# Layer 1's three adaptive pieces as one batch: one copy, three turns in a row

## The chip, the cores and the metric

The kernel runs on all 8 cores of one Trainium2 chip. Every core runs the same program on its own 8 of the 64 sequences; the cores exchange nothing. The time is that of the slowest core, in microseconds on the device. Each core has TensorE (PE, matmuls), VectorE (DVE), ScalarE (ACT), GpSimd (POOL) and SyncE (SP, which issues all transfers here).

## The reference, cut to what matters

Two transformer layers run over x of 64 x 64 x 256 (16 heads of 16, an MLP of 1024). What scales, shifts and gates each block is worked out from a condition vector per sequence. Layer 0 uses `cond @ W.T + b` for a scale and a shift; layer 1 uses one product for six such vectors:

```python
c6 = jax.nn.silu(c) @ Wc + bc                    # Wc: 256 x 1536
sh_msa, sc_msa, g_msa, sh_mlp, sc_mlp, g_mlp = jnp.split(c6, 6, axis=-1)
xm = _modulate(_ln(x), sh_msa, sc_msa)           # ln(x) * (1 + scale) + shift
...                                              # attention on xm gives y
x = x + g_msa[:, None, :] * (y @ Wo + bo)
xm2 = _modulate(_ln(x), sh_mlp, sc_mlp)
h = jax.nn.gelu(xm2 @ W1 + b1, approximate=False)
x = x + g_mlp[:, None, :] * (h @ W2 + b2)
```

## The kernel before, in words

A core's 8 sequences of 64 tokens form two streams, A and B, of 256 tokens each. A stream in a layer is a unit: A0, B0 (layer 0), A1, B1 (layer 1). Each engine has one program, and the order of its calls is written out by hand: one long list per engine, in which the units are interleaved. Semaphores tie the engines together; an engine runs its list strictly in order. So a call that waits holds up everything behind it in its engine's list.

The condition weights come in pieces of 256 x 512: `ada1` and `ada2` for layer 0, and `c0`, `c1`, `c2` for the three thirds of layer 1's product. `ada1` is multiplied early in another way. The four others (the list `LATER`) go through these steps:

- PE, `adaptive(name)`, L443: 16 matmuls. Four 32-row groups of the memory bank `b_mlp` (columns 0 to 127) receive the four 128-column chunks of the product; the lhs is the condition (for layer 1 its silu), padded to 32 rows.
- DVE, `take_rows(name)`, L830: copies these 128 columns into the tile `ada_rows`.
- PE, `turn_rows(name)`, L467: one transpose of `ada_rows` into columns 128 to 255 of `b_mlp`.
- DVE, `adaptive(name)`, L850: adds the bias column by column to the transposed chunks, into `adapt`; its semaphore is `ada_read`. Each next piece waits on PE for the `ada_read` of the one before, since all share the same two quarters of the bank.
- DVE, `take_gate(name)`, L840, for c1 and c2: two additions that put gate rows with their bias into `gate_rows`. These go to DRAM and come back spread over all rows later.

`b_mlp` also holds the values of unit B0 (`values(B0)`; ACT copies them into `vpairs`, L742) and later the MLP's output (L645, L654). The values of A0 lie in another bank. So c0 waits for `vpairs_done` of B0; ada2 waits only for the read of `ada1`'s scale.

The calls around them: `scores` (L570) multiplies queries with keys, `maxima` (L920) and `shifted` (L927) on DVE subtract the maxima, ACT takes the exponential (L727), PE turns the probabilities (`turn_probs`, L577), ACT copies them (L733), PE multiplies with the values (`weighted`, L589), DVE normalises (`take_y`: a reciprocal, L935, and a product, L938), PE turns y (`turn_y`, L414). `turn_normed` (L414) turns the layer-normed rows (`xn`, L884), `times_scale` (L897) and `plus_shift` (L904) modulate them, ACT rounds them (`norm_hi`, L701) and DVE keeps the rest (`norm_lo`, L908). `hidden` (L403, L407) is the first MLP product. POOL splits layer 0's and layer 1's weights (L1023) in the meantime.

Of the kernel before, what the change touches and what calls it, by code (L numbers as in the profile page):

```python
# [111 lines left out]
def build(nc, x, consts_in, mask, pieces, rows, out):  # L112
    ctx = ExitStack()
    with ctx:
# [39 lines left out]
        ada_rows = sb("ada_rows", [P, P])  # L154
# [236 lines left out]
        def _(pe):  # L391
# [53 lines left out]
            def adaptive(name):  # L445

                pe.wait_ge(s[f"in_{name}"], 16)
                n = LATER.index(name)
                if name == "ada2":
                    pe.wait_ge(s["const_in"], 16)  # L450

                    pe.wait_ge(s["scale_read"], 1)
                else:
                    pe.wait_ge(s["silu"], 1)

                    await_unit(pe, "vpairs_done", B0, per=2, k=2)
                    pe.wait_ge(s["ada_read"], n)
                cc = cond if name == "ada2" else silu_cond
                w = by_half(staged(name))
                for k in range(C):  # L460
                    for j in range(4):
                        mm = pe.matmul(b_mlp[j * ROWS_EACH:(j + 1) * ROWS_EACH, 0:P], cc[:, k, :],
                                       w[:, k, j * P:(j + 1) * P], start=(k == 0), stop=(k == C - 1),
                                       tile_position=(0, j * ROWS_EACH))
                mm.then_inc(s["ada_mm"], 1)

            def turn_rows(name):  # L467
                pe.wait_ge(s["ada_taken"], LATER.index(name) + 1)
                pe.transpose(b_mlp[:, P:2 * P], ada_rows[:, :], ident[:, :]).then_inc(s["ada_turned"], 1)
# [199 lines left out]
            hidden(3, A0); mlp_out_hi(0, A0); mlp_out_hi(1, A0); mlp_out_hi(2, A0); turn_normed(1, B0)  # L669
            mlp_out_hi(3, A0); mlp_out_lo(A0); hidden(0, B0); hidden(1, B0); hidden(2, B0); turn_normed(0, A1)  # L670
            hidden(3, B0); mlp_out_hi(0, B0); mlp_out_hi(1, B0); keys(A1); queries(A1); values(A1); scores(0, A1)
            mlp_out_hi(2, B0); scores(1, A1); mlp_out_hi(3, B0); mlp_out_lo(B0); turn_probs(0, 0, A1)
# [120 lines left out]
        def _(dve):  # L793
# [36 lines left out]
            def take_rows(name):  # L830
                n = LATER.index(name)
                dve.wait_ge(s["ada_mm"], n + 1)

                if n:
                    dve.wait_ge(s["ada_turned"], n)
                if name == "c2":
                    dve.wait_ge(s["gate_set"], C)
                dve.tensor_copy(ada_rows[:, :], b_mlp[:, 0:P]).then_inc(s["ada_taken"], 1)

            def take_gate(name):  # L840
                dve.wait_ge(s["ada_taken"], LATER.index(name) + 1)
                dve.wait_ge(s["rows_in"], 16)
                w = list(GATE_CHUNK).index(name)
                for j in range(C):
                    at = (GATE_CHUNK[name] + j) * ROWS_EACH
                    dve.tensor_tensor(gate_rows[at:at + B, w, :], ada_rows[at:at + B, :],
# [144 lines left out]
            residual(0, B0); stats(1, B0); variance(1, B0); normed(1, B0); hidden_lo(3, A0); times_scale(1, B0)  # L991
            plus_shift(1, B0); norm_lo(1, B0); residual(1, A0); stats(0, A1); variance(0, A1); normed(0, A1)
            take_gate("c2"); hidden_lo(1, B0); times_scale(0, A1); plus_shift(0, A1); norm_lo(0, A1); hidden_lo(3, B0)
            key_heads(A1); maxima(0, A1); shifted(0, 0, A1); shifted(0, 1, A1); maxima(1, A1); shifted(1, 0, A1)
            shifted(1, 1, A1); residual(1, B0); stats(0, B1); variance(0, B1); normed(0, B1); take_y(0, A1)
            take_y(1, A1); times_scale(0, B1); plus_shift(0, B1); norm_lo(0, B1); gated(0, A1); residual(0, A1)
            stats(1, A1); variance(1, A1); normed(1, A1); key_heads(B1); times_scale(1, A1); plus_shift(1, A1)
            maxima(0, B1); norm_lo(1, A1); shifted(0, 0, B1); shifted(0, 1, B1); maxima(1, B1); shifted(1, 0, B1)
            shifted(1, 1, B1); take_y(0, B1); take_y(1, B1); gated(0, B1); residual(0, B1); stats(1, B1)
            hidden_lo(1, A1); variance(1, B1); normed(1, B1); hidden_lo(3, A1); times_scale(1, B1); plus_shift(1, B1)  # L1000
            norm_lo(1, B1); gated(1, A1); hidden_lo(1, B1); hidden_lo(3, B1); gated_last(0); residual_last(0)
            gated_last(1); residual_last(1)
# [151 lines left out]
```

## Time and profile before

| | us |
|---|---|
| runs before: median (lowest to highest of 3) | 137.19 (136.62 to 138.08) |
| the profiled execution's own time | 136.77 |
| its span, slowest core (core 7) | 135.0 |
| spans of the 8 cores | 132.0 to 135.0 |
| busy PE / DVE / ACT / POOL on that core | 121.9 / 82.4 / 79.6 / 64.2 |

The span goes from the first to the last instruction of the core; the execution's own time has 1.77 us around it. Busy time of matmuls includes their pipelined tails, which overlap with the next one: what a group of matmuls costs PE is seen from the start of the next group. The granted clock is a share of TensorE's full 2.4 GHz. A time in square brackets in a row is a hole of the engine ahead of that instruction, with what ended it.

### The profile page before, as it was taken

What the parts mean: (1) busy time and instruction counts of PE and PEld (TensorE: products, weight loads), DVE (VectorE), ACT (ScalarE), POOL (GpSimd) and SP (SyncE); (2) the same over time, 40 slices, a digit from 0 to 9 for tenths busy, and PEclk for the clock granted to TensorE, in tenths of its full rate; (3) what the DMA queues carried; (4) which work ended last, traced back from release to release, by engine and by line L of the source; (5) the groups of instructions that cost most, each with busy time, mean ns of one, the idle gap of its engine ahead of it and who ended that gap; (6) DMA issues with size and microseconds to landing.
All of it is one profiled execution on the core that took longest, in us unless ns stands there. A gap on an engine that the chain in (4) does not pass through costs nothing.

```text
span 135.0 us, 3246 instructions; the slowest of 8 cores (132.0 to 135.0 us)
## 1 busy us (share of the span) xinstructions
PE 121.9 (90%) x1252; PEld 105.4 (78%) x1252; DVE 82.4 (61%) x170; ACT 79.6 (59%) x146; POOL 64.2 (48%) x94
## 2 busy tenths in 40 slices
PE   7948999989976899999989999889789989999990
PEld 6847775779635689989979879769668869899990
DVE  0605738907299891777794689778788228760223
ACT  3000339998736999624738697454649994418800
POOL 4200200891279669060814993630139836507590
PEclk9997799999999999999999999999999999999999
DMA  5699899997000004000000143101100000004002
GB/s 120 153 274 353 292 372 251 333 318 285 17 2 5 0 7 149 6 0 5 2 0 0 18 147 127 33 0 43 37 5 0 0 5 2 0 0 153 7 0 78
DMA packets 5511, 12.15 MB, mean 90 GB/s; under 512 B 600, under 2 KB 2936, under 8 KB 5496
## 3 DMA queue, kind: packets, MB, share of 16 engines
q1 hardware_dynamic: 5496, 11.94, 27.9%
q8 instruction: 10, 0.16, 0.5%
q14 instruction: 5, 0.04, 0.1%
HBM read 11.40 MB, written 0.54 MB: 88 GB/s over the span
## 4 chain that ended last, share of the span: by engine, by line
PE 20%; issue 15%; POOL 14%; DVE 4%; ACT 3%; DVEq 0%; POOLq 0%; ACTq 0%
POOL htlo L1063 4%; PE b_hid L403 4%; POOL w11lo L1023 3%; POOL w21lo L1023 3%; PE b_mlp L645 2%; PE b_mlp L654 2%; PE b_hid L407 2%; PE b_att L577 2%; PE b_att L403 2%; PE b_turn L604 1%; PE b_att L528 1%; PE b_att L645 1%; DVE xn L884 1%; POOL part L1055 1%; ACT L764 1%
## 5 line engine op out<-in xcount | busy, mean ns | idle before, releaser
L764 ACT ACTIVATE hid<-b_hid,consts 128x256 f32<-128x256 f32 x32 | 13.4, 471 | 7.0 <-PE b_hid L407 6.5
L1063 POOL TENSOR_TENSOR htlo<-hid,hthi 128x256 fp32r<-128x256 f32 x16 | 12.0, 769 | 9.9 <-ACT hthi L770 9.9
L708 ACT ACTIVATE kt<-b_att,consts 128x256 f32<-128x256 f32 x6 | 2.5, 471 | 16.3 <-PE b_att L395 13.7
L980 DVE TENSOR_TENSOR htlo<-hid,hthi 128x512 fp32r<-128x512 f32 x8 | 5.6, 701 | 10.4 <-ACT hthi L770 10.4
L727 ACT ACTIVATE prob<-prob 128x512 f32<-128x512 f32 x16 | 9.5, 627 | 4.1 <-DVE prob L927 4.1
L920 DVE TENSOR_REDUCE top<-b_att 128x16 f32<-128x1024 f32 x8 | 9.8, 1219 | 1.8 <-PE b_att L570 1.6
L927 DVE TENSOR_TENSOR prob<-b_att,top 128x512 f32<-128x512 f32 x16 | 10.3, 685 | 0.1
L770 ACT ACTIVATE hthi<-hid 128x512 fp32r<-128x512 f32 x16 | 10.0, 632 | 0.4
L577 PE MATMUL b_att<-consts,prob 128*128 128x128 f32 x64 | 9.1, 281 | 1.2 <-ACT prob L727 1.2
L733 ACT ACTIVATE probt<-b_att 128x512 f32<-128x512 f32 x16 | 8.9, 600 | 1.7 <-PE b_att L577 1.2
L1023 POOL TENSOR_TENSOR w10lo<-stage,w10hi 128x256 fp32r<-128x256 f32 x8 | 5.6, 722 | 8.1 <-ACT w10hi L687 8.1
L577 PEld LDWEIGHTS b_att<-consts,prob 128*128 128x128 f32 x64 | 6.8, 140 | 3.3 <-ACT prob L727 2.9
L570 PE MATMUL b_att<-kheads,qt 64*64 64x256 f32 x128 | 8.5, 387 | 0.7 <-ACT qt L722 0.7
L589 PEld LDWEIGHTS b_att<-vpairs,probt 128*64 128x64 f32 x256 | 7.9, 138 | 1.2 <-issue 1.2
L1023 POOL TENSOR_TENSOR w21lo<-ring,w21hi 128x256 fp32r<-128x256 f32 x8 | 6.5, 836 | 5.0 <-ACT w21hi L687 5.0
L403 PE MATMUL b_hid<-nrm1hi,w10hi 128*128 128x256 f32 x32 | 8.8, 296 | 0.0
L589 PE MATMUL b_att<-vpairs,probt 128*64 128x34 f32 x256 | 8.3, 225 | 0.5 <-ACT probt L733 0.4
L403 PE MATMUL b_hid<-nrm1hi,w11hi 128*128 128x256 f32 x32 | 8.7, 293 | 0.0
L403 PE MATMUL b_hid<-nrm1hi,w10lo 128*128 128x256 f32 x32 | 8.3, 282 | 0.0
L403 PE MATMUL b_hid<-nrm1hi,w11lo 128*128 128x256 f32 x32 | 8.3, 281 | 0.0
L604 PE MATMUL b_turn<-wvo,ytf 128*128 128x256 f32 x32 | 7.8, 387 | 0.4 <-ACT ytf L750 0.2
L1023 POOL TENSOR_TENSOR w20lo<-stage,w20hi 128x256 fp32r<-128x256 f32 x8 | 5.7, 730 | 5.2 <-ACT w20hi L687 5.2
(160 smaller groups left out, 351.5 us busy)
## 6 DMA issues: line engine op xcount, KB each, us to landing
stage<-in_pieces SPq DMA_DIRECT2D x8, 512.0 KB, 11.3
ring<-in_pieces SPq DMA_DIRECT2D x5, 512.0 KB, 18.5
wvo<-in_pieces SPq DMA_DIRECT2D x2, 512.0 KB, 13.9
gate<-gates_dram SPq DMA_DIRECT2D x8, 128.0 KB, 2.8
row<-in_rows SPq DMA_DIRECT2D x1, 640.0 KB, 13.9
stage<-in_pieces SPq DMA_DIRECT2D x2, 256.0 KB, 7.1
wqk<-in_pieces SPq DMA_DIRECT2D x2, 256.0 KB, 7.4
xinA<-in_x SPq DMA_DIRECT2D x1, 256.0 KB, 2.8
```

What stands on the lines that cost most here:

```text
L403: pe.matmul(o, lhs(k, a), rhs(k, b), start=(k == 0 and weight == 0), stop=False)
L577: mm = pe.transpose(att(t, r)[:, q * P:(q + 1) * P], prob[:, t, r, 2 * q:2 * q + 2, :].rearrange("p h k -> p (h k)"), ident[:, :])
L589: mm = pe.matmul(att(t, 0)[64 * j:64 * j + 64, pair * PAIR:(pair + 1) * PAIR], probt[:, t, r, q, 64 * j:64 * j + 64], vpairs[:, 2 * t + j, ...
L604: mm = pe.matmul(b_turn[:, t * H:(t + 1) * H], ytf[:, k, t * P:(t + 1) * P], whole[f"vo{u.layer}"][:, k, H:2 * H], start=(t == 0 and k == ...
L727: act.activation(prob[:, t, r], prob[:, t, r], ACT.Exp, scale=SCORE_SCALE[u.layer])\
L733: act.activation(probt[:, t, r], att(t, r).rearrange("p (q n) -> p q n", q=4), ACT.Copy)\
L764: act.activation(hid[:, jp % 2, e, :], b_hid[jp % 2][:, e * G:(e + 1) * G], ACT.Gelu, bias=c_(f"b1{u.layer}", 2 * jp + e)).then_inc(s["h_f ...
L770: act.activation(ht[0][:, 2 * jp:2 * jp + 2, :], hid[:, jp % 2], ACT.Copy).then_inc(s["h_hi"], 1)
L920: dve.tensor_reduce(top[:, t, :, :].rearrange("p r h -> p (r h)"), b_att[t][:, :].rearrange("p (h k) -> p h k", k=S), AX.X, ALU.max)\
L927: dve.tensor_tensor(prob[:, t, r], att(t, r).rearrange("p (h k) -> p h k", k=S), top[:, t, r, :].unsqueeze(2).broadcast_to([P, RH, S]), AL ...
L1023: op = pool.tensor_tensor(lo[:, at], staged(name)[:, at], raw(hi)[:, at], ALU.subtract)
L1063: op = pool.tensor_tensor(ht[1][:, j, :], hid[:, jp % 2, e], raw(ht[0][:, j, :]), ALU.subtract)
```

## The change

The three pieces of layer 1 become a batch. PE multiplies c0, c1 and c2 one behind the other (48 matmuls) into three quarters of `b_mlp`, in one place of its list (behind the second turn of B0's probabilities) where there were three places. DVE copies the three quarters with one instruction (128 x 384) into `ada_rows`, which has three parts now. PE transposes the three parts one behind the other back into the same quarters, and DVE adds the biases of all three in a row. ada2 keeps its own calls, but is turned back into the first quarter, and its matmuls get a wait for `vpairs_done` of A0. On DVE the calls move: no copy or bias of c0 and c1 between B0's maxima and shifts, the one copy behind the last `shifted` of B0, and the three biases and c1's gates behind `norm_lo(1, A0)`, ahead of B0's two `take_y`. Waits that counted pieces (`ada_mm`, `ada_taken`, `ada_turned`) count ada2 and the batch. ACT's, POOL's and SP's lists are unchanged.

```diff
-        ada_rows = sb("ada_rows", [P, P])
+        ada_rows = sb("ada_rows", [P, 3, P])
...
             elif EARLY[at] in LATER:
-                eng.wait_ge(s["ada_mm"], LATER.index(EARLY[at]) + 1)
+                eng.wait_ge(s["ada_mm"], 1 if EARLY[at] == LATER[0] else 2)
...
-            def adaptive(name):
-
-                pe.wait_ge(s[f"in_{name}"], 16)
-                n = LATER.index(name)
-                if name == "ada2":
-                    pe.wait_ge(s["const_in"], 16)
-
-                    pe.wait_ge(s["scale_read"], 1)
-                else:
-                    pe.wait_ge(s["silu"], 1)
-
-                    await_unit(pe, "vpairs_done", B0, per=2, k=2)
-                    pe.wait_ge(s["ada_read"], n)
-                cc = cond if name == "ada2" else silu_cond
+            def adaptive_products(name, cc, o):
+
                 w = by_half(staged(name))
                 for k in range(C):
                     for j in range(4):
-                        mm = pe.matmul(b_mlp[j * ROWS_EACH:(j + 1) * ROWS_EACH, 0:P], cc[:, k, :],
+                        mm = pe.matmul(o[j * ROWS_EACH:(j + 1) * ROWS_EACH, :], cc[:, k, :],
                                        w[:, k, j * P:(j + 1) * P], start=(k == 0), stop=(k == C - 1),
                                        tile_position=(0, j * ROWS_EACH))
+                return mm
+
+            def adaptive_second():
+
+                pe.wait_ge(s["in_ada2"], 16)
+                pe.wait_ge(s["const_in"], 16)
+                pe.wait_ge(s["scale_read"], 1)
+                await_unit(pe, "vpairs_done", A0, per=2, k=2)
+                adaptive_products("ada2", cond, b_mlp[:, 0:P]).then_inc(s["ada_mm"], 1)
+
+            def adaptive_rest():
+
+                pe.wait_ge(s["silu"], 1)
+                await_unit(pe, "vpairs_done", B0, per=2, k=2)
+                pe.wait_ge(s["ada_read"], 1)
+                for n, name in enumerate(LATER[1:]):
+                    pe.wait_ge(s[f"in_{name}"], 16)
+                    mm = adaptive_products(name, silu_cond, b_mlp[:, n * P:(n + 1) * P])
                 mm.then_inc(s["ada_mm"], 1)
 
-            def turn_rows(name):
-                pe.wait_ge(s["ada_taken"], LATER.index(name) + 1)
-                pe.transpose(b_mlp[:, P:2 * P], ada_rows[:, :], ident[:, :]).then_inc(s["ada_turned"], 1)
+            def turn_second():
+                pe.wait_ge(s["ada_taken"], 1)
+                pe.transpose(b_mlp[:, 0:P], ada_rows[:, 0, :], ident[:, :]).then_inc(s["ada_turned"], 1)
+
+            def turn_rest():
+                pe.wait_ge(s["ada_taken"], 2)
+                for n in range(3):
+                    mm = pe.transpose(b_mlp[:, n * P:(n + 1) * P], ada_rows[:, n, :], ident[:, :])
+                mm.then_inc(s["ada_turned"], 1)
...
-            queries(A0); mask_product(0, A0); turn_normed(0, B0); adaptive("ada2"); scores(0, A0); mask_product(1, A0)
+            queries(A0); mask_product(0, A0); turn_normed(0, B0); adaptive_second(); scores(0, A0); mask_product(1, A0)
             scores(1, A0); keys(B0); queries(B0); turn_probs(0, 0, A0); turn_probs(0, 1, A0); turn_probs(1, 0, A0)
-            turn_probs(1, 1, A0); turn_rows("ada2"); weighted(0, A0); weighted(1, A0); turn_y(0, A0); values(B0)
+            turn_probs(1, 1, A0); turn_second(); weighted(0, A0); weighted(1, A0); turn_y(0, A0); values(B0)
             turn_y(1, A0); attention_out(0, A0); attention_out(1, A0); mask_product(0, B0); scores(0, B0)
-            adaptive("c0"); mask_product(1, B0); scores(1, B0); turn_probs(0, 0, B0); turn_normed(1, A0)
-            turn_rows("c0"); turn_probs(0, 1, B0); adaptive("c1"); turn_probs(1, 0, B0); turn_rows("c1")
-            turn_probs(1, 1, B0); weighted(0, B0); weighted(1, B0); hidden(0, A0); adaptive("c2"); turn_y(0, B0)
-            turn_y(1, B0); hidden(1, A0); hidden(2, A0); turn_rows("c2"); attention_out(0, B0); attention_out(1, B0)
...
+            mask_product(1, B0); scores(1, B0); turn_probs(0, 0, B0); turn_normed(1, A0); turn_probs(0, 1, B0)
+            adaptive_rest(); turn_probs(1, 0, B0); turn_rest(); turn_probs(1, 1, B0); weighted(0, B0); weighted(1, B0)
+            hidden(0, A0); turn_y(0, B0); turn_y(1, B0); hidden(1, A0); hidden(2, A0); attention_out(0, B0)
...
-            def take_rows(name):
-                n = LATER.index(name)
-                dve.wait_ge(s["ada_mm"], n + 1)
-
-                if n:
-                    dve.wait_ge(s["ada_turned"], n)
-                if name == "c2":
-                    dve.wait_ge(s["gate_set"], C)
-                dve.tensor_copy(ada_rows[:, :], b_mlp[:, 0:P]).then_inc(s["ada_taken"], 1)
+            def rows_second():
+                dve.wait_ge(s["ada_mm"], 1)
+                dve.tensor_copy(ada_rows[:, 0, :], b_mlp[:, 0:P]).then_inc(s["ada_taken"], 1)
+
+            def rows_rest():
+                dve.wait_ge(s["ada_mm"], 2)
+                dve.wait_ge(s["ada_turned"], 1)
+                dve.tensor_copy(ada_rows[:, :, :].rearrange("p n q -> p (n q)"), b_mlp[:, 0:3 * P])\
+                   .then_inc(s["ada_taken"], 1)
...
-            times_scale(0, B0); take_rows("ada2"); plus_shift(0, B0); maxima(0, A0); shifted(0, 0, A0); maxima(1, A0)
+            times_scale(0, B0); rows_second(); plus_shift(0, B0); maxima(0, A0); shifted(0, 0, A0); maxima(1, A0)
             shifted(0, 1, A0); shifted(1, 0, A0); shifted(1, 1, A0); take_y(0, A0); adaptive("ada2"); take_y(1, A0)
-            key_heads(B0); residual(0, A0); stats(1, A0); variance(1, A0); maxima(0, B0); take_rows("c0")
-            shifted(0, 0, B0); shifted(0, 1, B0); normed(1, A0); maxima(1, B0); adaptive("c0"); shifted(1, 0, B0)
-            shifted(1, 1, B0); take_rows("c1"); times_scale(1, A0); plus_shift(1, A0); norm_lo(1, A0); adaptive("c1")
-            take_y(0, B0); take_y(1, B0); take_gate("c1"); take_rows("c2"); hidden_lo(1, A0); adaptive("c2")
...
+            key_heads(B0); residual(0, A0); stats(1, A0); variance(1, A0); maxima(0, B0); shifted(0, 0, B0)
+            shifted(0, 1, B0); normed(1, A0); maxima(1, B0); shifted(1, 0, B0); shifted(1, 1, B0); rows_rest()
+            times_scale(1, A0); plus_shift(1, A0); norm_lo(1, A0); adaptive("c0"); adaptive("c1"); adaptive("c2")
+            take_gate("c1"); take_y(0, B0); take_y(1, B0); hidden_lo(1, A0); residual(0, B0); stats(1, B0)
...
```

## Rows read from the trace of the kernel before

**Rows 1.** Stretches, core 7: length, busy us and count by engine, PE's granted clock, DMA.
```profile
37.00:46.00 9.00, 6.46 (x92) 4.01 (x84) 8.86 (x19) 5.39 (x10) 8.10 (x12) 1.00 0.01 3
46.00:60.00 14.00, 13.77 (x166) 12.99 (x167) 8.53 (x21) 11.00 (x22) 7.99 (x12) 1.00 0.13 39
```

**Rows 2.** PE in order of time, 20 to 32 us: start, length, what.
```profile
20.37 0.65 PE L462 MATMUL b_mlp<-stage,consts 128*32 128x128 f32 x16
...
27.00 2.22 PE L577 MATMUL b_att<-consts,prob 128*128 128x128 f32 x16
...
29.76 2.11 PE L589 MATMUL b_att<-vpairs,probt 128*64 128x34 f32 x64 [0.43 <-ACT probt L733]
```

**Rows 3.** ACT in order of time, 20 to 31 us.
```profile
20.30 1.24 ACT L742 ACTIVATE vpairs<-b_att 64x512 f32<-64x512 f32 x2
...
26.32 2.19 ACT L727 ACTIVATE prob<-prob 128x512 f32<-128x512 f32 x4
28.53 2.06 ACT L733 ACTIVATE probt<-b_att 128x512 f32<-128x512 f32 x4
```

**Rows 4.** DVE in order of time, near 25 us.
```profile
25.11 1.88 DVE L927 TENSOR_TENSOR prob<-b_att,top 128x512 f32<-128x512 f32 x3
```

**Rows 5.** PE in order of time, 43 to 56 us.
```profile
43.53 0.64 PE L462 MATMUL b_mlp<-stage,silu_cond 128*32 128x128 f32 x16
...
45.91 2.06 PE L589 MATMUL b_att<-vpairs,probt 128*64 128x34 f32 x64
...
49.52 0.64 PE L462 MATMUL b_mlp<-stage,silu_cond 128*32 128x128 f32 x16
50.10 0.66 PE L414 MATMUL b_att<-consts,yn 128*128 128x128 f32 x4
...
53.44 0.27 PE L469 MATMUL b_mlp<-consts,ada_rows 128*128 128x128 f32 x1
53.55 1.89 PE L604 MATMUL b_turn<-wvo,ytf 128*128 128x256 f32 x8
```

**Rows 6.** DVE in order of time, 40 to 69 us.
```profile
40.86 1.29 DVE L884 TENSOR_SCALAR xn<-xresA,moments1A,rstd1A 128x256 f32<-128x256 f32 x2
...
44.52 0.28 DVE L838 COPY ada_rows<-b_mlp 128x128 f32<-128x128 f32 x1
...
45.44 1.30 DVE L904 TENSOR_TENSOR mod1A<-mod1A,adapt 128x512 f32<-128x512 f32 x1
47.43 0.69 DVE L908 TENSOR_TENSOR nrm1lo<-mod1A,nrm1hi 128x512 fp32r<-128x512 f32 x1 [0.69 <-ACT nrm1hi L701]
...
48.12 0.25 DVE L935 RECIPROCAL inv<-b_att 128x16 f32<-128x16 f32 x1
...
49.37 1.36 DVE L846 TENSOR_TENSOR gate_rows<-ada_rows,row 8x128 f32<-8x128 f32 x2
...
68.23 0.60 DVE L846 TENSOR_TENSOR gate_rows<-ada_rows,row 8x128 f32<-8x128 f32 x2
```

**Rows 7.** POOL in order of time, 40 to 52 us.
```profile
40.54 1.46 POOL L1023 TENSOR_TENSOR w20lo<-stage,w20hi 128x256 fp32r<-128x256 f32 x2
...
43.39 2.79 POOL L1023 TENSOR_TENSOR w20lo<-stage,w20hi 128x256 fp32r<-128x256 f32 x4
48.42 2.90 POOL L1023 TENSOR_TENSOR wqk1lo<-ring,wqk1hi 128x256 fp32r<-128x256 f32 x4 [2.24 <-ACT wqk1hi L687]
```

**Rows 8.** ACT in order of time, near 47 us.
```profile
46.77 0.63 ACT L701 ACTIVATE nrm1hi<-mod1A 128x512 fp32r<-128x512 f32 x1 [0.15 <-DVE mod1A L904]
```

**Rows 9.** The first keys on core 7: PE in order of time.
```profile
8.72 1.06 PE L429 MATMUL b_mlp<-consts,stage 128*128 128x8 f32 x8 [1.88 <-DMA stage<-in_pieces]
...
12.21 3.50 PE L395 MATMUL b_att<-mod0A,wqk 128*128 128x256 f32 x8 [0.39 <-DVE mod0A L904]
```

**Rows 10.** The first keys on core 0: PE in order of time.
```profile
11.08 1.97 PE L395 MATMUL b_att<-mod0A,wqk 128*128 128x256 f32 x8 [0.38 <-DVE mod0A L904]
```

**Rows 11.** A stretch of core 7, columns as in rows 1.
```profile
12.00:15.00 3.00, 2.79 (x7) 2.28 (x8) 1.73 (x8) 0.00 (x0) 0.00 (x0) 0.50 0.97 342
```

More of the change, by code:

```diff
@@ L669, in _ @@
[L669 to L672, printed above, removed]
+            mask_product(1, B0); scores(1, B0); turn_probs(0, 0, B0); turn_normed(1, A0); turn_probs(0, 1, B0)
@@ new lines, in _ @@
+            adaptive_rest(); turn_probs(1, 0, B0); turn_rest(); turn_probs(1, 1, B0); weighted(0, B0); weighted(1, B0)
+            hidden(0, A0); turn_y(0, B0); turn_y(1, B0); hidden(1, A0); hidden(2, A0); attention_out(0, B0)
+            attention_out(1, B0); hidden(3, A0); mlp_out_hi(0, A0); mlp_out_hi(1, A0); mlp_out_hi(2, A0)
+            turn_normed(1, B0); mlp_out_hi(3, A0); mlp_out_lo(A0); hidden(0, B0); hidden(1, B0); hidden(2, B0)
+            turn_normed(0, A1); hidden(3, B0); mlp_out_hi(0, B0); mlp_out_hi(1, B0); keys(A1); queries(A1); values(A1)
@@ L673, in _ @@
+            scores(0, A1); mlp_out_hi(2, B0); scores(1, A1); mlp_out_hi(3, B0); mlp_out_lo(B0); turn_probs(0, 0, A1)
             turn_probs(0, 1, A1); turn_probs(1, 0, A1); turn_probs(1, 1, A1); weighted(0, A1); weighted(1, A1)
@@ L845, in take_gate @@
                     at = (GATE_CHUNK[name] + j) * ROWS_EACH
-                    dve.tensor_tensor(gate_rows[at:at + B, w, :], ada_rows[at:at + B, :],
+                    dve.tensor_tensor(gate_rows[at:at + B, w, :], ada_rows[at:at + B, LATER.index(name) - 1, :],
                                       row[at:at + B, ROWS.index(f"bg{w}"), j * P:(j + 1) * P], ALU.add)\
@@ L851, in adaptive @@
                 n = LATER.index(name)
-                dve.wait_ge(s["ada_turned"], n + 1)
+                dve.wait_ge(s["ada_turned"], 2 if n else 1)
                 dve.wait_ge(s["one_added"], 2)
                 first, number = FEATURE_CHUNKS[name]
-                values_ = b_mlp[:, P:2 * P].rearrange("p (j b) -> p j b", j=4)[:, first:first + number, 0:B]
+                at = max(n - 1, 0) * P
+                values_ = b_mlp[:, at:at + P].rearrange("p (j b) -> p j b", j=4)[:, first:first + number, 0:B]
                 take_chunks(values_, name, first, number).then_inc(s["ada_read"], 1)
@@ L988, in _ @@
-            shifted(0, 0, B0); shifted(0, 1, B0); normed(1, A0); maxima(1, B0); adaptive("c0"); shifted(1, 0, B0)
-            shifted(1, 1, B0); take_rows("c1"); times_scale(1, A0); plus_shift(1, A0); norm_lo(1, A0); adaptive("c1")
-            take_y(0, B0); take_y(1, B0); take_gate("c1"); take_rows("c2"); hidden_lo(1, A0); adaptive("c2")
-            residual(0, B0); stats(1, B0); variance(1, B0); normed(1, B0); hidden_lo(3, A0); times_scale(1, B0)
-            plus_shift(1, B0); norm_lo(1, B0); residual(1, A0); stats(0, A1); variance(0, A1); normed(0, A1)
@@ L993, in _ @@
[L993 to L1002, printed above, removed]
+            key_heads(B0); residual(0, A0); stats(1, A0); variance(1, A0); maxima(0, B0); shifted(0, 0, B0)
@@ new lines, in _ @@
+            shifted(0, 1, B0); normed(1, A0); maxima(1, B0); shifted(1, 0, B0); shifted(1, 1, B0); rows_rest()
+            times_scale(1, A0); plus_shift(1, A0); norm_lo(1, A0); adaptive("c0"); adaptive("c1"); adaptive("c2")
+            take_gate("c1"); take_y(0, B0); take_y(1, B0); hidden_lo(1, A0); residual(0, B0); stats(1, B0)
+            variance(1, B0); normed(1, B0); hidden_lo(3, A0); times_scale(1, B0); plus_shift(1, B0); norm_lo(1, B0)
+            residual(1, A0); stats(0, A1); variance(0, A1); normed(0, A1); take_gate("c2"); hidden_lo(1, B0)
@@ new lines, in _ @@
+            times_scale(0, A1); plus_shift(0, A1); norm_lo(0, A1); hidden_lo(3, B0); key_heads(A1); maxima(0, A1)
+            shifted(0, 0, A1); shifted(0, 1, A1); maxima(1, A1); shifted(1, 0, A1); shifted(1, 1, A1); residual(1, B0)
+            stats(0, B1); variance(0, B1); normed(0, B1); take_y(0, A1); take_y(1, A1); times_scale(0, B1)
+            plus_shift(0, B1); norm_lo(0, B1); gated(0, A1); residual(0, A1); stats(1, A1); variance(1, A1)
+            normed(1, A1); key_heads(B1); times_scale(1, A1); plus_shift(1, A1); maxima(0, B1); norm_lo(1, A1)
@@ L1004, in _ @@
+            shifted(0, 0, B1); shifted(0, 1, B1); maxima(1, B1); shifted(1, 0, B1); shifted(1, 1, B1); take_y(0, B1)
+            take_y(1, B1); gated(0, B1); residual(0, B1); stats(1, B1); hidden_lo(1, A1); variance(1, B1)
+            normed(1, B1); hidden_lo(3, A1); times_scale(1, B1); plus_shift(1, B1); norm_lo(1, B1); gated(1, A1)
+            hidden_lo(1, B1); hidden_lo(3, B1); gated_last(0); residual_last(0); gated_last(1); residual_last(1)
         @block.gpsimd
```

2 lines of the change are left out of this document (1 added, 1 removed).

## The prediction

> **What bounds the kernel now.** I read the table of stretches first, then each engine's order of time around the edited calls. From 46 to 60 us TensorE (PE) is busy 13.77 of 14 us, and work that leaves or enters that stretch moves the end one for one [rows 1]. From 37 to 46 us the stretch looks different: PE 6.46 of 9 us, VectorE (DVE) 8.86 [rows 1]. There DVE sets the pace, and PE has holes of 2.5 us in all, one of them ahead of the piece c0, which waits for the copy of stream B's values. Behind 60 us PE's holes are short, and what ends them (statistics, inverse roots, the normalised rows) starts from PE's own products. I know no work there with a time of its own, so I carry a delay at 55 us to the end in full. All loads that matter have landed: the adaptive pieces stand ahead of layer 1's weights in the queue, and c0 did not wait for one.
>
> **First part: the new wait of ada2.** The pieces' code is now shared, but the piece of layer 0 (ada2) also gets a wait that it did not have: for both copies of stream A's values (vpairs). Before, its 16 products began at 20.37 us behind nothing late [rows 2], and stream A's scores right behind them. ScalarE's two copies run from 20.30 for 1.24, to 21.54 [rows 3]. PE executes in order, so ada2 starts at about 21.65, with 0.1 for the release: 1.3 us later. Queued behind it on PE are the first scores, the second mask product and scores, keys and queries of B, and the turns of the probabilities; on DVE the copy of ada2's rows, plus_shift of B and the first maxima wait for it.
>
> How much survives? DVE's maxima and shifts have nothing to hide behind: the three shifts that began at 25.11 and ended at 26.99 [rows 4] end at 28.3. ScalarE had slack: its four exponentials run from 26.32 to 28.51 [rows 3], the last beginning near 27.9. It now begins when its shift is there, at 28.35, and the four probability copies begin about 0.45 later. PE's turns begin at 28.3 instead of 27.00, take the same 2.06, and with the turn of ada2's row end near 30.45. The weighted sums began at 29.76 after a hole of 0.43 [rows 2], and the two copies they need now end at about 30.2. So weighted starts near 30.45: 0.7 late. The hole and ScalarE's slack take up 0.6 of the 1.3. Bounds: 0.55 if the release costs nothing and the queue closes up, 0.85 if the release takes 0.15 more. I take 0.7. From there on every step to 37 us is PE's chain, and the shift stays. Below I give times without it and add it at the end.
>
> **Second part: what leaves 37 to 46 us.** c0's 16 products, its wait, its copy (0.28 [rows 6]), its turn and its chunk go. That makes the second scores 1.3 us earlier, but worth nothing: the maximum they feed stands in DVE's order behind the normalised rows. Those rows take 1.29 for two [rows 6] while GpSimd (POOL) runs a pair of 0.73 us subtractions beside them [rows 7]; they end at 42.15, just behind that pair (42.00). If DVE reaches them 0.2 earlier they most likely end where they did. Range 0 to 0.2; I take 0.
>
> **Third part: the batch.** It now stands behind the second turn of probabilities. c1 stood there at 43.53 [rows 5]; without c0's turn (0.11) and the wait for c0's chunk it begins near 43.3. A piece holds PE for 0.58 (49.52 to 50.10) [rows 5], so three hold it 1.74, to 45.05. The copy of three quarters starts only behind the last product, at 45.15. A 128-column copy takes 0.28 [rows 6], a 512-column operation out of the same memory 0.63 (1.88 for three) [rows 4]; for 384 columns I estimate 0.55. So it ends at 45.7. PE has by then done the third turn of probabilities (about 0.55), waits about 0.1, turns three rows (0.11 each, 53.44 to 53.55) [rows 5] and reaches the last probabilities at 46.1, weighted at 46.7 instead of 45.91 [rows 5]: 0.8 late.
>
> The Trainium skill ("VectorE: DVE Perf Modes", Rules for kernel authors) advises to minimise the number of DVE instructions. By it one copy instead of three would be a gain of about 0.3 us, from the 0.28 row. I book nothing, as the one copy waits for the last of 48 products and PE's next probabilities wait behind its turns.
>
> ScalarE's last probability copy (0.55 at the pace of four in 2.06 [rows 3]) now begins at 46.75, and the rounding of the modulated rows behind it (46.77 to 47.40 before) [rows 8] ends at about 47.95: 0.55 late. DVE's own multiply and add can't be earlier than before in effect: its add took 1.30, where the subtraction of the same size behind it took 0.69 [rows 6], and ended 0.56 behind POOL's last w20 quarter (46.18) [rows 7]; now it begins behind that quarter, takes 0.69 and ends near 47.0. It no longer decides.
>
> **Fourth part: DVE's order behind it.** Before: norm_lo at 47.43, one chunk, the two y, then c1's gates at 49.37 [rows 6]. Now: norm_lo at 47.98, three chunks (0.1 each), the gates, then the two y. The gates thus stand in front of y. They took 1.36 for two at 49.37, beside POOL's qk1 quarters (48.42 for 2.90), and 0.60 at 68.23 with POOL idle [rows 6, 7]. POOL's quarters begin 1.0 behind the rounding, so near 48.95, and the gates near 48.85: they meet. Bounds 0.6 and 1.4; I take 1.1: one free, one held up.
>
> The Trainium skill ("SBUF — State Buffer", SBUF: two separate sides) says that a DVE operation with two SBUF inputs and a GpSimd one exclude each other for a whole instruction. The two gate rows agree with it; by it the second gate waits for one quarter of 0.73, which gives about the same 1.1.
>
> So the first reciprocal starts at 49.95 instead of 48.12 [rows 6]; from there the two y took 1.25 (the gates follow at 49.37) and the last result 0.1 more, so y is whole at 51.3. PE ends hidden(0) at 49.52 + 0.77 = 50.3 and used to turn y at once (50.10, after c2) [rows 5]; now it waits for y, turns the second at 51.35 and begins hidden(1) at 51.55 instead of 50.5: 1.05 late. c2's products were left out on the way (their 0.58 is in that sum), and its turn (0.11) goes before attention_out, which stood at 53.55 [rows 5]. Net at attention_out: 0.95 late. Bounds: 0.2 (gates 0.6, rounding late by only 0.25, hidden(0) as computed) and 1.45 (gates 1.4, rounding 0.1 later still).
>
> c1 and c2 have no other user nearby: layer 1 wants the chunks behind 68 us only, c2's gates stay where they are (68.23) [rows 6], and the transfer of the gates follows those. SP's and POOL's orders are not touched, and the new counts of ada_mm release ScalarE's late splits earlier than they are reached.
>
> **Sum.** 0.7 + 0.95 = 1.65 us. Against the profiled execution, 136.77 us (span 135.0 and 1.77 around it): 138.4. The median of the runs is 137.19, 0.4 above; I give 137.19 + 1.65 = 138.8. Bounds 0.75 to 2.3, so 137.9 to 139.5.
>
> **The rivals.**
> 1. *Only the first wait is left (+0.9, 138.1; chance 0.25).* The gates run free of POOL, or the rounding is hardly late, so y comes at about 50.6 and only 0.2 remains of the late part. For it: gates and quarters meet within 0.1 us, and an order the other way costs little. Against: three chunks, gates and a later rounding all stand ahead of y.
> 2. *Faster (136.5; 0.05).* c2's 0.58 and its turn's 0.11 leave the stretch in which PE never waits: 0.69 less. It decides if y is whole before PE has finished hidden(0) and if the wait of ada2 is absorbed before 37 us. Against: PE's only hole on that way is 0.43 [rows 2], and y would have to be whole at 50.3.
> 3. *The clock falls in the new hole (140.3; 0.07).* On core 7 the granted clock was 0.50, the lower of the two levels (1.2 of 2.4 GHz), while the first keys ran [rows 11]: 3.50 us, where core 0 needed 1.97 [rows 9, 10]. Core 7 had waited 1.88 us for a load shortly before [rows 9]. The new hole of 1.2 us is not much shorter. The price would be 1.5 us, the difference of those rows. Against: the holes between 37 and 46 us add up to 2.5 us, at a granted clock of 1.00 [rows 1].
> 4. The forecast, both delays: 138.8; 0.63, its own range 138.3 to 139.5.
>
> **How the numbers follow.** A measurement here tells a change from none at about 1%, 1.4 us. The forecast lies over that line with about 0.53 of its 0.63, the clock's 0.07 too: slower 0.60. Rival 1, most of rival 2 and the rest of the forecast lie within: 0.38. Faster by over 1% (under 135.8) needs more than all that is taken out of PE's full stretch: 0.02. The range runs from rival 1's lower end to the upper bound, with 0.3 on each side for the spread of a median (the three runs differ by 1.46): 137.6 to 139.8. The clock, the faster case and a little of the edges stay out, under 2 in 10.
>
> **What would show it.** Right: ada2's products at about 1.2 us behind the queries with a hole ended by vpairs; weighted of A 0.7 late; a batch of 48 products in a row, one copy of 0.5 to 0.6; the turns of y waiting on DVE's yn, behind gates of 0.3 and 0.7. Wrong: ada2 still directly behind the turned rows of B, or the first weighted sums on time (then 0.7 goes); y ready when hidden(0) ends (then the late part goes); or a later hole of PE that shrinks by what was lost, so that the end does not move as attention_out did.

## The result, and the profile after

The changed kernel took 139.15 us (median of 4 runs, 138.46 to 140.23); its ratio to the kernel before is 1.016, 95% interval [1.009, 1.023], so it is some 2.2 us slower. The forecast was 138.8. The direction and the range held, but that it came so near is in part luck: 1.4 us of the loss came from something that the forecast had argued away, and the terms of its sum were together 0.7 us too large.

Steps are compared on cores whose first keys took 1.97 us [rows 10]; on others, as core 7 before, these ran at the lower clock and took 3.50 [rows 9], and everything behind them lies later by that. I count from the start of the first keys. Of the changed kernel's profiled execution (140.23 us) I read core 2; two lines of the list of spans and mean clocks, its own and that of the slowest core:

```profile
core 2: 134.5 us, clock 0.987
core 6: 138.4 us, clock 0.963
```

Core 0 before, whose first keys began at 11.08 [rows 10], is the partner (span 132.3 us). Its PE in order of time:

```profile
27.09 2.11 PE L589 MATMUL b_att<-vpairs,probt 128*64 128x34 f32 x64 [0.44 <-ACT probt L733]
...
35.76 0.72 PE L462 MATMUL b_mlp<-stage,silu_cond 128*32 128x128 f32 x16 [0.73 <-ACT vpairs L742]
...
38.39 0.66 PE L577 MATMUL b_att<-consts,prob 128*128 128x128 f32 x4 [0.57 <-ACT prob L727]
39.53 0.66 PE L414 MATMUL b_turn<-consts,xn 128*128 128x128 f32 x4 [0.49 <-DVE xn L884]
...
42.06 0.66 PE L577 MATMUL b_att<-consts,prob 128*128 128x128 f32 x4 [0.56 <-ACT prob L727]
...
43.24 2.06 PE L589 MATMUL b_att<-vpairs,probt 128*64 128x34 f32 x64
```

The changed kernel, core 2, PE in order of time (start, length, what, hole ahead); these rows answer to rows 2 and 5:

```profile
10.99 1.97 PE L395 MATMUL b_att<-mod0A,wqk 128*128 128x256 f32 x8 [0.38 <-DVE mod0A L916]
...
18.92 0.65 PE L450 MATMUL b_mlp<-stage,consts 128*32 128x128 f32 x16 [1.24 <-ACT vpairs L753]
...
27.45 2.11 PE L601 MATMUL b_att<-vpairs,probt 128*64 128x34 f32 x64
...
38.68 0.66 PE L589 MATMUL b_att<-consts,prob 128*128 128x128 f32 x4 [1.95 <-ACT prob L738]
39.88 1.12 PE L414 MATMUL b_turn<-consts,xn 128*128 128x128 f32 x4 [0.55 <-DVE xn L896]
40.79 1.06 PE L589 MATMUL b_att<-consts,prob 128*128 128x128 f32 x4
41.78 2.03 PE L450 MATMUL b_mlp<-stage,silu_cond 128*32 128x128 f32 x48
...
44.50 0.55 PE L480 MATMUL b_mlp<-consts,ada_rows 128*128 128x128 f32 x3
...
45.41 2.06 PE L601 MATMUL b_att<-vpairs,probt 128*64 128x34 f32 x64
...
49.37 0.44 PE L414 MATMUL b_att<-consts,yn 128*128 128x128 f32 x2 [0.28 <-DVE yn L950]
49.99 0.44 PE L414 MATMUL b_att<-consts,yn 128*128 128x128 f32 x2 [0.18 <-DVE yn L950]
```

Two things stand out. The new hole of ada2 is there, 1.24 us, ended by vpairs. And on core 2 between 36.6 and 38.7 PE now has one hole of 1.95 us, where before c0's products and the mask and scores behind them lay between a hole of 0.73 and one of 0.57. Behind it the four turns of the normalised rows hold 1.12 us instead of 0.66, and the batch 2.03. The table of stretches of the same core shows why (columns as in rows 1: length; busy time and count of PE, weight loads, DVE, ACT and POOL; granted clock; DMA's share and GB/s):

```profile
36.00:39.00 3.00, 1.05 (x19) 0.53 (x12) 2.97 (x5) 1.00 (x2) 2.81 (x5) 1.00 0.14 59
39.00:42.00 3.00, 2.45 (x17) 1.87 (x17) 2.96 (x5) 0.93 (x3) 3.00 (x5) 0.58 0.02 5
42.00:45.00 3.00, 2.90 (x57) 2.40 (x50) 1.40 (x3) 2.09 (x4) 1.85 (x3) 0.85 0.00 0
45.00:48.00 3.00, 3.00 (x74) 2.79 (x73) 2.03 (x8) 2.51 (x5) 0.34 (x1) 1.00 0.03 8
```

On core 2 the granted clock fell to its lower level (0.50, 1.2 GHz) shortly after the hole and came back during the batch. It fell and came back on all 8 cores, at times between 38 and 48 us, behind the same hole of 1.95. In none of the four timed executions had any core a mean clock above 0.987, which is core 2's; before, six of the eight had 0.995 or more. Before, no core left 1.00 from 36 to 50 us; core 0:

```profile
39.00:42.00 3.00, 1.89 (x26) 1.37 (x25) 3.00 (x6) 1.82 (x4) 3.00 (x5) 1.00 0.02 5
```

DVE of the changed kernel, core 2, in order of time, answers to rows 6:

```profile
43.89 0.56 DVE L848 COPY ada_rows<-b_mlp 128x384 f32<-128x384 f32 x1 [1.60 <-PE b_mlp L450]
...
45.08 0.69 DVE L916 TENSOR_TENSOR mod1A<-mod1A,adapt 128x512 f32<-128x512 f32 x1
46.67 0.69 DVE L920 TENSOR_TENSOR nrm1lo<-mod1A,nrm1hi 128x512 fp32r<-128x512 f32 x1 [0.90 <-ACT nrm1hi L712]
47.28 0.34 DVE L825 TENSOR_TENSOR adapt<-b_mlp,consts 128x32 f32<-128x32 f32 x3
47.54 1.02 DVE L857 TENSOR_TENSOR gate_rows<-ada_rows,row 8x128 f32<-8x128 f32 x2
48.60 0.26 DVE L947 RECIPROCAL inv<-b_att 128x16 f32<-128x16 f32 x1
```

Three chunks and the gates stand ahead of the first reciprocal, as forecast. POOL's quarters begin just behind the first gate:

```profile
47.66 2.87 POOL L1034 TENSOR_TENSOR wqk1lo<-ring,wqk1hi 128x256 fp32r<-128x256 f32 x4 [3.81 <-ACT wqk1hi L698]
```

Where the time went, in us from the first keys (wA and wB are the weighted sums of A and B, "out" is B's attention_out, "end" the core's last instruction):

| | ada2 | wA | batch: start, length | wB | out | end |
|---|---|---|---|---|---|---|
| before, core 0 | | 16.01 | c0 at 24.68 | 32.16 | 39.80 | 121.2 |
| after, core 2 | 7.93 | 16.46 | 30.79, 2.03 | 34.42 | 42.12 | 123.5 |
| later by | | 0.45 | | 2.26 | 2.32 | 2.3 |

So on this core nearly the whole loss exists at wB; behind it almost nothing is added or given back. On the four other cores whose first keys took 1.97, wB lies between 34.23 and 34.57.

### The profile page after: what moved, and what is told of

Same layout as the page of the kernel before. It is cut to its first block, busy times and chain, and to the rows that moved or that the text cites. A ratio compares the mean times of both kernels' runs of the same rounds, so it can differ in the third digit from the quotient of the medians.

```text
span 138.4 us, 3239 instructions; the slowest of 8 cores (134.5 to 138.4 us)
## 1 busy us (share of the span) xinstructions
PE 125.5 (91%) x1252; PEld 108.1 (78%) x1252; DVE 81.7 (59%) x168; ACT 79.6 (58%) x146; POOL 64.2 (46%) x94
## 4 chain that ended last, share of the span: by engine, by line
PE 19%; issue 14%; POOL 13%; DVE 4%; ACT 3%; DVEq 0%; POOLq 0%; ACTq 0%
POOL htlo L1074 4%; PE b_hid L403 3%; POOL w11lo L1034 3%; POOL w21lo L1034 3%; PE b_mlp L666 2%; PE b_mlp L657 2%; PE b_hid L407 2%; PE b_att L589 2%; PE b_att L403 2%; PE b_turn L616 1%; PE b_att L657 1%; PE b_att L540 1%; DVE xn L896 1%; POOL part L1066 1%; ACT L775 1%
## 5 line engine op out<-in xcount | busy, mean ns | idle before, releaser
L421 PE MATMUL b_att<-warm 128*64 128x256 bf16 x40 | 8.2, 394 | 0.9 <-POOL warm L1019 0.9
```

## The experiments

Edits are against the changed kernel unless another is named. Matmuls called filler multiply a tile of zeros, the one that the kernel's warm-up uses, into a bank that is free there; nothing reads them. Times of steps as in the table above, on cores whose first keys took 1.97 us. "Fell" counts, of 8 cores in the profiled execution, those whose granted clock went to 0.50 somewhere from 36 to 50 us; the others held. The ratios are to runs of the kernel before on the same chip.

| | ratio of times, 95% | fell | wA | wB | out | end |
|---|---|---|---|---|---|---|
| kernel before | | 0 | 16.01 | 32.16 | 39.80 | 121.2 |
| changed kernel | 1.016 [1.009, 1.023] | 8 | 16.46 | 34.42 | 42.12 | 123.5 |
| no wait of ada2: cores that held | 1.016 [1.010, 1.022] | 6 | 16.01 | 32.58 | 40.28 | 121.6 |
| the same: core 2, fell | | | 16.01 | 33.89 | 41.58 | 123.1 |
| filler in the holes | 1.006 [1.001, 1.011] | 0 | 16.46 | 33.04 | 40.72 | 122.2 |
| half the filler: cores that held | one run | 2 | 16.46 | 33.03 | 40.73 | 122.2 |
| kernel before with the wait | 1.010 [1.003, 1.018] | 0 | 16.46 | 32.61 | 40.25 | not read |
| y ahead of chunks and gates: core 1, fell | 1.015 [0.998, 1.032] | 8 | 16.46 | 34.08 | 41.01 | 122.5 |
| batch in the hole: cores that held | 1.006 [1.000, 1.012] | 3 | 16.46 | 32.78 | 40.56 | 122.05 |
| all together | 0.995 [0.991, 0.999] | 0 | 16.01 | 32.33 | 39.36 | 120.8 |
| all together, rows late | 0.994 [0.990, 0.999] | 0 | 16.02 | 32.17 | 39.43 | 120.8 |
| the same, no filler: cores that held | 1.015 [1.000, 1.030] | 1 | 16.01 | 32.17 | 39.43 | 120.9 |

**The wait of ada2 taken away.** A0's values lie in another bank, so nothing needs it.

```diff
-                await_unit(pe, "vpairs_done", A0, per=2, k=2)
```

> The changed kernel without the new wait of ada2. Both theories: ada2's products follow the turned rows of B at once, the 1.24 us hole goes, the first weighted sums come 0.45 us earlier relative to the first keys (1.3 of the wait, 0.85 of it absorbed), and the span of a core with an undisturbed start falls by 0.45 us (134.5 to about 134.05). The clock of the batch stays as in the changed kernel (0.50 for some 3.4 us). If the wait were absorbed later on, nothing would move.

In the profiled execution of this run the matmuls took about twice their length from start to end (the first keys 3.89 us, span 229.9), so it shows nothing of the change; a second run of the same edit follows. Three other timings, 137.8 to 138.75, gave 1.011 [0.998, 1.023].

> The changed kernel without the new wait of ada2, once more. Counted from the first keys of a core: first weighted sums at 16.0 instead of 16.46, the second attention_out at 41.7 instead of 42.15 (0.45 earlier), the clock of the batch still falling to 0.50 on every core. If the 0.45 is absorbed further on, attention_out stays at 42.1.

ada2 began at 6.62 and wA at 16.01, as before the change: the wait costs 0.45 at wA. The timings (1.016) don't resolve 0.45 us. The run gave something better: two outcomes of one kernel. Core 1, in order of time, and a stretch:

```profile
10.95 1.97 PE L395 MATMUL b_att<-mod0A,wqk 128*128 128x256 f32 x8 [0.38 <-DVE mod0A L915]
...
38.20 0.66 PE L588 MATMUL b_att<-consts,prob 128*128 128x128 f32 x4 [1.95 <-ACT prob L737]
...
40.42 1.52 PE L450 MATMUL b_mlp<-stage,silu_cond 128*32 128x128 f32 x48
...
43.53 2.06 PE L600 MATMUL b_att<-vpairs,probt 128*64 128x34 f32 x64
...
39.00:42.00 3.00, 2.60 (x57) 2.19 (x58) 2.77 (x4) 1.84 (x4) 3.00 (x6) 1.00 0.02 5
```

Core 2 of the same execution, first keys at 11.59:

```profile
38.83 0.66 PE L588 MATMUL b_att<-consts,prob 128*128 128x128 f32 x4 [1.95 <-ACT prob L737]
...
41.93 1.94 PE L450 MATMUL b_mlp<-stage,silu_cond 128*32 128x128 f32 x48
...
45.48 2.06 PE L600 MATMUL b_att<-vpairs,probt 128*64 128x34 f32 x64
...
39.00:42.00 3.00, 2.45 (x16) 1.88 (x19) 2.96 (x5) 0.97 (x2) 3.00 (x6) 0.57 0.02 5
```

The holes are the same to the hundredth (1.95 and 0.55), the clock is not, and wB differs by 33.89 - 32.58 = 1.31. On the three other cores with undisturbed first keys that fell, the difference was 1.21, 1.73 and 2.69.

**The holes filled.** Nothing of the kernel's own work moves.

```diff
-            mask_product(1, B0); scores(1, B0); turn_probs(0, 0, B0); turn_normed(1, A0); turn_probs(0, 1, B0)
-            adaptive_rest(); turn_probs(1, 0, B0); turn_rest(); turn_probs(1, 1, B0); weighted(0, B0); weighted(1, B0)
+            mask_product(1, B0); scores(1, B0); filler(14); turn_probs(0, 0, B0); filler(4); turn_normed(1, A0)
+            turn_probs(0, 1, B0); adaptive_rest(); turn_probs(1, 0, B0); turn_rest(); turn_probs(1, 1, B0); weighted(0, B0); weighted(1, B0)
```

> The changed kernel with 14 + 4 idle products (warm tile times itself, into a bank that is free there) in the two holes ahead of the batch; nothing waits for them. Clock theory: the granted clock stays 1.00 from 38 to 48 us, the 48 products take 1.74 us instead of 2.0 to 2.8, weighted sums of B come 1.0 us earlier, and 0.9 us is left at the end, since y then waits a little more for the gates: undisturbed cores at about 133.6. Rival (the batch itself and the order behind it are slow, the clock is a by-product): the batch stays at 2 us or more and the span does not move, or grows by the filler.

Core 1, PE in order of time, first keys at 10.81, and a stretch:

```profile
36.48 1.72 PE L427 MATMUL b_hid<-warm 128*64 128x256 bf16 x14
38.50 0.66 PE L595 MATMUL b_att<-consts,prob 128*128 128x128 f32 x4 [0.31 <-ACT prob L744]
39.09 0.62 PE L427 MATMUL b_hid<-warm 128*64 128x256 bf16 x4
...
40.74 1.52 PE L456 MATMUL b_mlp<-stage,silu_cond 128*32 128x128 f32 x48
...
43.85 2.06 PE L607 MATMUL b_att<-vpairs,probt 128*64 128x34 f32 x64
...
39.00:42.00 3.00, 3.00 (x62) 2.46 (x60) 2.96 (x4) 1.69 (x4) 3.00 (x5) 1.00 0.00 0
```

18 products whose result nobody reads made these steps faster: the first turn of B's probabilities begins as late as without them (27.69 from the first keys), but the batch holds 1.52 again and wB is at 33.04 instead of 34.42. No core fell. That is 1.38 us at wB for the clock alone (1.19 to 1.53 against the other cores of the changed kernel), and what is left over the kernel before is 0.92 at out. The cores that held without any filler say the same: their 32.58 is 33.04 less the 0.45 of the wait. The ratio went from 1.016 to 1.006, with intervals that still touch, so the steps carry this and not the timings.

**Half the filler.** Six products at the head of the large hole (`filler(6)` behind `scores(1, B0)`), none in the second.

> The changed kernel with only 6 idle products, at the beginning of the hole of 1.95 us; 1.3 us of it and the second of 0.55 stay open. Between the two known ends: with 18 idle products no core fell to 0.50 and the weighted sums of B came at 33.04 from the first keys; with none all eight fell and they came at 34.2 to 34.6. Clock theory: a part of the cores falls, and each core's weighted sums are at 33.04 where the clock held and 1.2 or more later where it fell, with nothing in between that the clock does not explain.

A hole of 1.18 is left behind them. Six cores held (wB 33.03 or 33.04 on the five whose first keys took 1.97), two fell: on core 2 the batch took 2.54 and wB was at 34.65. Two instead of eight suggests that the shorter hole helps, though it is one execution; the cure is not whole.

**The kernel before with ada2's wait alone.**

```diff
                     pe.wait_ge(s["scale_read"], 1)
+                    await_unit(pe, "vpairs_done", A0, per=2, k=2)
```

> The kernel before with one line more: ada2's products wait for both copies of A's values, as in the changed kernel. Theory: first weighted sums at 16.46 instead of 16.01 from the first keys, attention_out at 40.25 instead of 39.80, the granted clock 1.00 between 38 and 48 us, since c0 still splits the hole: 0.45 us longer. If the hole of 1.24 us itself lowered the clock, a stretch at 0.50 follows it and the loss is about 1.5 us.

Core 2, first keys at 11.04, PE and a stretch:

```profile
18.97 0.65 PE L463 MATMUL b_mlp<-stage,consts 128*32 128x128 f32 x16 [1.24 <-ACT vpairs L743]
...
43.64 2.06 PE L590 MATMUL b_att<-vpairs,probt 128*64 128x34 f32 x64
...
39.00:42.00 3.00, 2.30 (x29) 1.58 (x27) 3.00 (x6) 1.76 (x4) 3.00 (x5) 1.00 0.02 5
```

The same hole of 1.24, wB 0.45 late (32.61 against 32.16), and the clock at 1.00 from 18 to 48 us. So the hole of ada2 does not pull the clock down, and its price is 0.45. From 54 to 60 us the granted clock was 0.85 to 0.90 on six cores; why stays open, so the end isn't read. The ratio of 1.010 is more than 0.45 us would give, and that rest is not explained either.

**y ahead of the chunks and gates.**

```diff
-            times_scale(1, A0); plus_shift(1, A0); norm_lo(1, A0); adaptive("c0"); adaptive("c1"); adaptive("c2")
-            take_gate("c1"); take_y(0, B0); take_y(1, B0); hidden_lo(1, A0); residual(0, B0); stats(1, B0)
+            times_scale(1, A0); plus_shift(1, A0); norm_lo(1, A0); take_y(0, B0); take_y(1, B0)
+            adaptive("c0"); adaptive("c1"); adaptive("c2"); take_gate("c1"); hidden_lo(1, A0); residual(0, B0); stats(1, B0)
```

> The changed kernel with DVE's three chunks and c1's gates behind the two y of B instead of ahead of them. If the order holds PE up: the holes ahead of the turns of y (0.28 and 0.18 us) go, hidden(1) and the end come 0.45 us earlier (undisturbed cores about 134.05). If the clock alone made the loss, y is hardly late and the end moves by under 0.15.

Core 1, first keys at 10.90. PE turns y in one group with no hole:

```profile
44.98 2.06 PE L601 MATMUL b_att<-vpairs,probt 128*64 128x34 f32 x64
...
48.50 0.60 PE L414 MATMUL b_att<-consts,yn 128*128 128x128 f32 x4
...
51.91 1.89 PE L616 MATMUL b_turn<-wvo,ytf 128*128 128x256 f32 x8
```

From wB to out it is 6.93 us, against 7.70 in the changed kernel and 7.64 before. So the order costs 0.77, and c2's products and turn, gone from here, give 0.71 back. The clock fell here too, since nothing was done about the hole.

**The batch moved into the hole.**

```diff
-            mask_product(1, B0); scores(1, B0); turn_probs(0, 0, B0); turn_normed(1, A0); turn_probs(0, 1, B0)
-            adaptive_rest(); turn_probs(1, 0, B0); turn_rest(); turn_probs(1, 1, B0); weighted(0, B0); weighted(1, B0)
+            mask_product(1, B0); scores(1, B0); adaptive_rest(); turn_probs(0, 0, B0); turn_normed(1, A0)
+            turn_probs(0, 1, B0); turn_probs(1, 0, B0); turn_rest(); turn_probs(1, 1, B0); weighted(0, B0); weighted(1, B0)
```

> The changed kernel with the batch of 48 products moved up behind the second scores of B, into the hole of 1.95 us that PE has there. Clock theory: the hole is filled by work, the clock stays 1.00, the batch costs PE nothing, weighted sums of B come as early after the first keys as in the kernel before plus the 0.45 of ada2 (1.8 us earlier than in the changed kernel); then y waits for the gates and 0.4 of that is lost again: span 1.4 us shorter, about 133.1 on undisturbed cores. Rival (place and order do not matter, only the number of products): no change over 0.3.

The 48 products are hidden and run at full clock (1.52). But a hole opens where they stood. Core 0, first keys at 11.18:

```profile
36.85 1.52 PE L450 MATMUL b_mlp<-stage,silu_cond 128*32 128x128 f32 x48
...
42.62 0.66 PE L589 MATMUL b_att<-consts,prob 128*128 128x128 f32 x4 [1.43 <-ACT prob L738]
```

That hole waits for the probabilities, which this order of PE did not make earlier; so wB gains only 0.26 against the filler version (32.78 and 33.04), not the 1.5 of the products. Behind the new hole three cores fell. Core 3, a stretch:

```profile
42.00:45.00 3.00, 2.79 (x21) 2.46 (x21) 2.18 (x4) 1.74 (x4) 1.66 (x3) 0.58 0.00 0
```

**All of it together.** No wait of ada2, batch in the hole, y first, and filler of 4, 4 and 11 products in the holes that remain.

> The changed kernel with all that helped, and the wait undone: batch behind the second scores of B, no new wait of ada2, y ahead of the chunks and gates, and 4 + 4 + 11 idle products in the holes that are left. If the three losses are what they seem (0.45, 1.33, 0.77), they add: weighted sums of B at 32.3 from the first keys, attention_out at 39.3, 0.5 earlier than in the kernel before, on every core at clock 1.00: about 0.4% faster than before. If two of them were the same loss seen twice, attention_out stays at 39.8 or later.

Of the four cores whose first keys took 1.97, two ran at 1.00 until behind out, which came at 39.35 and 39.36, 0.44 earlier than before. The two others were at 0.81 from about 25 to 40 us and had 40.75 and 40.83. This slowdown began ahead of the place of the change, so it is not the fall looked at here. The second version also puts the copy and the gates behind y, and the turns behind hidden(2). Its edit against the first, cut to the lines that move:

```diff
-            turn_normed(1, A0); turn_probs(0, 1, B0); filler(11); turn_probs(1, 0, B0); turn_rest(); turn_probs(1, 1, B0); weighted(0, B0); weighted(1, B0)
-            hidden(0, A0); turn_y(0, B0); turn_y(1, B0); hidden(1, A0); hidden(2, A0); attention_out(0, B0)
+            turn_normed(1, A0); turn_probs(0, 1, B0); filler(11); turn_probs(1, 0, B0); turn_probs(1, 1, B0)
+            weighted(0, B0); weighted(1, B0); hidden(0, A0); turn_y(0, B0); turn_y(1, B0); hidden(1, A0)
+            hidden(2, A0); turn_rest(); attention_out(0, B0)
...
-            shifted(0, 1, B0); normed(1, A0); maxima(1, B0); shifted(1, 0, B0); shifted(1, 1, B0); rows_rest()
-            times_scale(1, A0); plus_shift(1, A0); norm_lo(1, A0); take_y(0, B0); take_y(1, B0)
-            adaptive("c0"); adaptive("c1"); adaptive("c2"); take_gate("c1"); hidden_lo(1, A0); residual(0, B0); stats(1, B0)
+            shifted(0, 1, B0); normed(1, A0); maxima(1, B0); shifted(1, 0, B0); shifted(1, 1, B0)
+            times_scale(1, A0); plus_shift(1, A0); norm_lo(1, A0); take_y(0, B0); take_y(1, B0); rows_rest()
+            take_gate("c1"); hidden_lo(1, A0); adaptive("c0"); adaptive("c1"); adaptive("c2"); residual(0, B0); stats(1, B0)
```

> As the one before, with the one copy of DVE and the three turns of PE moved out of the chain ahead of the weighted sums: copy and gates behind the two y, turns behind hidden(2). Then nothing of the batch stands between B's scores and its weighted sums: these at 31.9 from the first keys, attention_out at 39.1 (three turns, 0.33, on its way), 0.7 earlier than before: 0.5% faster than before.

Core 1, first keys at 11.17:

```profile
36.40 1.52 PE L456 MATMUL b_mlp<-stage,silu_cond 128*32 128x128 f32 x48
...
43.34 2.06 PE L606 MATMUL b_att<-vpairs,probt 128*64 128x34 f32 x64
...
50.59 1.89 PE L621 MATMUL b_turn<-wvo,ytf 128*128 128x256 f32 x8
```

Both beat the kernel before, by half a per cent: 0.994 [0.990, 0.999], and 0.4 us at the end of a core (120.8 against 121.2). That is less than c1 and c2 taken off the path might give, since wB is where it was (32.17 against 32.16). The next run, the same without filler, shows what PE waits for ahead of wB: 0.51 and 1.43 for the probabilities and 0.56 for the normalised rows, and no product of the batch is among it. The gain of 0.37 arises between wB and out (7.26 against 7.64).

**The last one without filler.** All three calls of `filler` are gone, the rest stays.

> The last version without its 4 + 4 + 11 idle products. PE then has holes of about 0.5, 0.55 and 1.4 us between the batch and the last probabilities. If the work in the hole is enough for the clock, all is as with the fillers (weighted sums of B at 32.2 from the first keys, attention_out at 39.4). If the holes that are left still lower it, some cores show a stretch at 0.50 near 42 us and weighted sums 0.5 to 1.2 later.

On six cores the steps were the same within 0.03 (32.17, 39.43) with a hole of 1.43 left open. Core 4, whose first keys ran at the lower clock too, fell 1.8 us behind that hole, and its out came 3.0 later than on those six, measured from the end of the first keys. A stretch of it:

```profile
45.00:48.00 3.00, 3.00 (x50) 2.93 (x48) 1.72 (x5) 2.98 (x4) 1.51 (x3) 0.50 0.03 8
```

The time of a run is that of its slowest core, so one core that falls is enough. The interval of the ratio, 1.015, reaches down to 1.000, and it was measured on another chip than 0.994; that the filler makes the difference is not shown.

## Why the prediction was right or wrong, step by step

**The wait of ada2: right in kind, 0.45 instead of 0.7.** The hole of 1.24 is ended by vpairs, as computed. 1.31 late at ada2 became 1.19 at the first turn of A's probabilities, 0.88 at the turn of ada2's row, and 0.45 at wA. What was wrong is the 2.06 that the 16 turns were said to need: 0.31 of it was waiting for exponentials (four in 2.19 [rows 3]). Started late, they hold 1.75. The hole ahead of the weighted sums went as forecast. Two runs give the same 0.45, one with the wait added to the kernel before and one with it removed from the changed kernel.

**What leaves 37 to 46 us: worth nothing for the rows, as forecast.** The turn of the normalised rows begins at 28.89 from the first keys, 0.44 behind the 28.45 of before: the shift of ada2's wait and nothing else. But that step asked only what the removal gains, not what PE does in the time set free.

**The batch: the step that failed.** "Three hold it 1.74" assumed the full clock, and the sum put the fall of the clock at nothing. At full clock 48 products hold 1.52, less than forecast; in the changed kernel they held 2.03 behind turns that were slow as well. The fall costs 1.38 at wB (34.42 against 33.04 with filler). It is shown by the run that alters only whether PE idles, and by two cores with equal holes at unequal clocks. The rival of a falling clock was there, at 0.07 and 1.5 us; its price was about right, its place wrong. It put the fall behind ada2's hole, where the clock stays at 1.00. And its argument against, that the holes between 37 and 46 us add up to 2.5 at a clock of 1.00 [rows 1], was the clue misread: those were four holes of at most 0.74, with c0's and c1's products among them, and the change takes c0's out. Why some cores hold with the same holes stays open.

The Trainium skill ("TensorE: Matmul & The Clock Gate", What's actually happening) puts it that the throttled state is the default and activity is what releases it. The traces agree: products without use kept the granted clock at 1.00 where the changed kernel showed 0.58.

**The late copy: 0.43 instead of 0.8.** The three pieces hold 1.52, not 1.74, and PE's third turn of probabilities covers more of the copy, which took 0.56 (0.55 forecast). DVE's add took 0.69, not 1.30, as forecast: it began at 45.08, and POOL's w20 quarters had ended at 43.86.

**The gates ahead of y: mechanism right, sizes near.** They took 1.02 for two, forecast 1.1, the second beside POOL's quarters; y kept PE waiting (0.28 and 0.18). The order costs 0.77, c2's products and turn give 0.71 back (0.69 by the forecast's rows): net 0.06 from wB to out, forecast 0.15.

**Carried to the end in full: right on core 2.** From out to the end it is 81.4 us there, as before; so it is on five other cores of the changed kernel, to 0.1. On cores 4 and 7 it is 82.6, though DVE's last result comes as long behind out as on core 2 (79.3); what is 1.2 longer there lies behind that result.

In sum: forecast 0.7 + 0.95 = 1.65; measured on core 2 0.45 (wait), 0.43 (copy), 0.06 (gates) and 1.38 (clock) = 2.32. The three forecast terms were 0.25, 0.37 and 0.09 too large, which hid half of the missing clock: the nearness of 138.8 to 139.15 is luck to that extent. Without the fall the change would have cost 0.9, which is the rival with only the first wait left, in size though not in kind.

## What to carry to other kernels

A small product in a hole does two jobs: it does its work for nothing, and it breaks up the hole. So when work is taken out of a stretch in which PE waits, list the holes with what lies between them, form the merged hole, and price a fall of the granted clock over what follows it: on one core it cost 1.2 to 1.5 us in the changed kernel and 1.0 to 3.0 in its variants. Where a merged hole can't be avoided, products without use into a free bank can fill it. Here they delayed nothing: the first turn of B's probabilities began at 27.69 with them and without.

## What the runs showed of the hardware that I had not expected

- A hole of 1.95 us with one of 0.55 shortly behind it lowered the clock on all 8 cores of the changed kernel, but only on 6 of 8 of a kernel with the same two holes. One of 1.18 with the same 0.55 behind it lowered it on 2 of 8. A hole of 1.43 behind two of about 0.5 lowered it on 3 cores of one kernel and 1 of another. A hole of 1.24 with PE busy on both sides, and holes of 0.73, 0.57, 0.49 and 0.56 with products between them, lowered it on none. What decides between cores with equal holes stays open.
- In one execution the matmuls took about twice their length on all 8 cores (first keys 3.89 us for 1.97, the batch 2.98 for 1.52, span 229.9) while DVE and ScalarE took theirs as ever (an addition of 0.69, a probability copy of 0.60) and the granted clock was recorded as 1.000 on every core. So that column does not show every slowdown; the length of a known group of matmuls does.
